# Gate rows by DMA for more items of two mixture-of-experts layers

### Which function is being tuned?

```python
an = _rmsnorm(attn_out, gamma2)                       # 128 features a token
shared = gelu(an @ sh_w1 + sh_b1) @ sh_w2 + sh_b2
aff = softmax(an @ router_w + router_b)               # 31 experts
topv, topi = top_k(aff, 3)
gates = sum(one_hot(topi, 31) * topv[..., None], axis=-2)
h = gelu(einsum('bsd,edh->besh', an, re_w1) + re_b1)  # every expert, every token
routed = einsum('bse,besh,ehd->bsd', gates, h, re_w2) + einsum('bse,ed->bsd', gates, re_b2)
return shared + routed + an + attn_out
...
x = x + 0.5 * ffn(layernorm(x)); x = x + retention(layernorm(x)); x = x + 0.5 * ffn(layernorm(x))
```

### What was edited?

The first item whose gate comes by DMA is item 8 instead of 10 in the first token half, and item 2 (item 34 of the layer) instead of 10 (item 42) in the second. The transfers of a layer go from 22 to 27, the `spread` matmuls from 18 to 8. The slots, the tables and the moments at which these are written stay as they are.

```diff
--- before.py
+++ after.py
@@ -147,7 +147,7 @@
 IN_TAIL = 2
 FIRST_RESIDUAL_AFTER = {3 + 2 * i: i for i in range(4)}
 SPREAD_FIRST = 6
-ROWS_FROM = 10
+ROWS_FROM = (8, 2)
 OUT_AFTER = ITEMS + 14
 NEXT_YT, NEXT_Z = ITEMS + 1, ITEMS + 8
 BY_TOKEN = 4
@@ -325,7 +325,8 @@
         logits_ps = (four[1], proj_ps)
         gT_ps = (pt_ps[0][0:PARTS * SLOT, 0:SEQ], proj_ps[0:PARTS * SLOT, 0:SEQ])
         gate_rows = slice(2 * SLOT, 3 * SLOT)
-        row_groups = [(e, e + 1) for e in range(ALL_ITEMS) if e % ITEMS >= ROWS_FROM and e % 2 == 0]
+        by_rows = lambda e: e % ITEMS >= ROWS_FROM[e // ITEMS]
+        row_groups = [(e, e + 1) for e in range(0, ALL_ITEMS, 2) if by_rows(e)]
         group_of = {e: j for j, group in enumerate(row_groups) for e in group}
         row_slots = [PT_all[:, j * T:(j + 1) * T] for j in range(3)] + [C[:, j, :] for j in range(HP)]
 
@@ -361,7 +362,6 @@
         item = lambda e: (e // ITEMS, e % ITEMS)
         routed = lambda e: (e // ITEMS) * EXPERTS + e % ITEMS - 1
         gate_ps = lambda e: four[2 + routed(e) % 2][:, 0:SEQ]
-        by_rows = lambda e: e % ITEMS >= ROWS_FROM
 
         by_token = lambda layer, e: layer == FFN1 and e >= ALL_ITEMS - BY_TOKEN
         y_last_ps = [bank[:, 0:P] for bank in (proj_ps, pt_ps[0])]
@@ -424,7 +424,7 @@
         g_ready, gT_acc, gT_out = signal("g_ready", CB), signal("gT_acc", CB), signal("gT_out", CB)
         gF_out = signal("gF_out", CB)
         h_acc, h_out = signal("h_acc", ALL_ITEMS), signal("h_out", ALL_ITEMS)
-        gb_acc, hg_out = signal("gb_acc", CB * (ROWS_FROM - 1)), signal("hg_out", CB * EXPERTS)
+        gb_acc, hg_out = signal("gb_acc", sum(ROWS_FROM) - CB), signal("hg_out", CB * EXPERTS)
         ex_out = signal("ex_out", ALL_ITEMS - CB)
         y_acc, y_out, yt_acc = signal("y_acc", CB), signal("y_out", CB), signal("yt_acc", CB)
 
@@ -597,13 +597,13 @@
             def rows(layer):
 
                 for j, group in enumerate(row_groups):
-                    if group[0] == ROWS_FROM:
+                    if group[0] == ROWS_FROM[0]:
                         table_out(layer, 0)
                         sp.wait_ge(s_table, 16 * (CB * (layer // FFN1) + 1))
                         sp.wait_ge(c_acc.sem, c_acc.at(layer, UNITS))
                     if j == 3:
                         sp.wait_ge(o_acc.sem, o_acc.at(layer, CB))
-                    if group[0] == ITEMS + ROWS_FROM:
+                    if group[0] == ITEMS + ROWS_FROM[1]:
                         table_out(layer, 1)
                         sp.wait_ge(s_table, 16 * (CB * (layer // FFN1) + 2))
                     slots = row_slots
@@ -1765,7 +1765,7 @@
                     dve.wait_ge(h_out.sem, h_out.at(layer, e + 1))
                     dve.tensor_tensor(hsb[e % NH], hsb[e % NH], row_of(layer, e), ALU.mult).then_inc(hg_out.sem, 1)
                     return
-                dve.wait_ge(gb_acc.sem, gb_acc.at(layer, (e // ITEMS) * (ROWS_FROM - 1) + e % ITEMS))
+                dve.wait_ge(gb_acc.sem, gb_acc.at(layer, (e // ITEMS) * (ROWS_FROM[0] - 1) + e % ITEMS))
                 dve.wait_ge(h_out.sem, h_out.at(layer, e + 1))
                 dve.tensor_tensor(hsb[e % NH], hsb[e % NH], gate_ps(e), ALU.mult).then_inc(hg_out.sem, 1)
```

### What does the profiler show before the change?

The page is one execution under the profiler, slowest core; times in us unless marked ns, Lnnn a source line. Parts: engine busy times, 40 slices in busy tenths (PEclk is TensorE's granted clock), DMA queues, the critical chain, the costliest instruction groups (busy, mean ns, idle before and its releaser), DMA issues.

```text
span 322.2 us, 6895 instructions; the slowest of 8 cores (321.4 to 322.2 us)
## 1 busy us (share of the span) xinstructions
PE 306.7 (95%) x2300; PEld 261.4 (81%) x2300; DVE 229.9 (71%) x739; ACT 223.4 (69%) x621; POOL 159.6 (50%) x253
## 2 busy tenths in 40 slices
PE   7777999999999999999999889899999999999996
PEld 7645777787899999997889778677778789999996
DVE  3999888865479838849799468998984645763552
ACT  3767878959896666537466767688885987656562
POOL 2247988976234622114177732798997623140000
PEclk9999999999999999999999999999999999999999
DMA  6981545252468049200000000222220005803740
GB/s 140 243 261 42 173 152 154 97 169 83 115 121 244 0 66 284 84 0 0 2 1 2 2 0 34 81 86 83 82 78 24 2 2 104 260 1 102 103 177 16
DMA packets 18434, 29.54 MB, mean 92 GB/s; under 512 B 3040, under 2 KB 6112, under 8 KB 18272
## 3 DMA queue, kind: packets, MB, share of 16 engines
q1 hardware_dynamic: 18400, 29.11, 32.4%
HBM read 22.15 MB, written 0.39 MB: 70 GB/s over the span
## 4 chain that ended last, share of the span: by engine, by line
PE 73%; DVE 13%; ACT 5%; POOL 3%; issue 2%; DMA 2%; SPq 1%; DVEq 0%
PE scores L1072 10%; PE bank L1072 9%; PE transposes L1306 9%; PE bank L1306 8%; PE scores L1130 6%; PE transposes L1072 6%; PE transposes L1148 5%; PE bank L1105 5%; PE bank L1161 5%; DMA G<-in_wv 2%; PE bank L1162 2%; DVE E L1674 1%; ACT G L856 1%; PE scores L1283 1%; PE scores L1134 1%
## 5 line engine op out<-in xcount | busy, mean ns | idle before, releaser
L856 ACT ACTIVATE G<-scores,negm 128x128 f32<-128x128 f32 (+1 forms) x128 | 52.2, 421 | 20.4 <-DVE negm L1709 12.4
L725 POOL TENSOR_SCALAR G<-G,rinv 128x128 f32<-128x128 f32 (+1 forms) x128 | 52.9, 433 | 11.0 <-DVE rinv L1702 10.9
L932 ACT ACTIVATE V<-scores,c_cols 128x256 f32<-128x256 f32 x86 | 40.0, 475 | 20.5 <-PE scores L1072 20.3
L1766 DVE TENSOR_TENSOR V<-V,C 128x256 f32<-128x256 f32 x64 | 30.6, 497 | 11.2 <-ACT V L932 7.0
L1072 PE MATMUL scores<-actH,hi_rew 128*128 128x256 f32 x84 | 37.3, 444 | 0.0
L1306 PE MATMUL transposes<-V,c_rew 128*128 128x256 f32 x124 | 37.0, 380 | 0.0
L684 POOL TENSOR_TENSOR E<-E 128x512 f32<-128x512 f32 x25 | 32.9, 1315 | 3.4 <-DMA E<-E 2.6
L1130 PE MATMUL scores<-E 64*128 64x128 f32 (+1 forms) x256 | 29.6, 349 | 3.7 <-POOL E L687 1.9
L1306 PE MATMUL bank<-V,c_rew 128*128 128x256 f32 x116 | 32.6, 379 | 0.0
L932 ACT ACTIVATE V<-transposes,c_cols 128x256 f32<-128x256 f32 x42 | 20.0, 476 | 13.4 <-PE transposes L1072 13.4
L843 ACT ACTIVATE PT<-transposes 128x768 f32<-128x768 f32 x32 | 26.2, 819 | 2.0 <-PE transposes L1148 2.0
(11 more groups left out here) (330 smaller groups left out, 903.6 us busy)
## 6 DMA issues: line engine op xcount, KB each, us to landing
C<-gates SPq DMA_DIRECT2D x32, 256.0 KB, 8.5
E<-E SPq DMA_DIRECT2D x50, 128.0 KB, 2.1
PT<-gates SPq DMA_DIRECT2D x12, 256.0 KB, 6.1
staged<-in_rew SPq DMA_DIRECT2D x7, 256.0 KB, 6.8
c_rew<-in_rew SPq DMA_DIRECT2D x7, 256.0 KB, 3.0
c_decay<-in_decay SPq DMA_DIRECT2D x1, 1024.0 KB, 7.3
G<-in_wv SPq DMA_DIRECT2D x2, 256.0 KB, 6.3
c_ow<-in_ow SPq DMA_DIRECT2D x1, 512.0 KB, 7.7
```

Source lines behind the costliest of these rows:

```text
L725: last = pool.tensor_scalar(w, w, rinv[:, n % NPB, q, h:h + 1], 1.0, ALU.mult, ALU.mult)
L856: last = act.activation(prob[:, u % NPB, h, a:b], S[u % 2][:, h, a:b], ACT.Exp, bias=negm[:, u % 2, q, h:h + 1], scale=-1.0 if layer == FF ...
L932: act.activation(hsb[e % NH], h_ps(e), ACT.Gelu, bias=col("shb1") if k == 0 else col("reb1", k - 1)).then_inc(h_out.sem, 1)
L1766: dve.tensor_tensor(hsb[e % NH], hsb[e % NH], row_of(layer, e), ALU.mult).then_inc(hg_out.sem, 1)
```

### How fast was the old version?

| | |
|---|---|
| time, median of 3 runs | 325.08 us (324.3 to 325.45) |
| profiled execution: its time | 324.0 us |
| profiled execution: span of the slowest core | 322.2 us (321.4 to 322.2 over the cores) |
| granted TensorE clock, every core | 1.000 |
| busy in the span: PE, DVE, ACT, POOL | 95%, 71%, 69%, 50% |
| `spread` matmuls (L1283) | 36 |
| row transfers of 256 KB (L615) | 44 |
| chain that ended last, by engine | PE 73%, DVE 13%, ACT 5%, POOL 3%, issue 2%, DMA 2% |

### Did it help?

The edit cost 1.2% of the run time.

The changed kernel takes 328.5 us (median of 6, 328.12 to 329.06) against 324.89 us before: a ratio of 1.0119, 95% interval 1.0107 to 1.013. It is slower by 1.2%. One of the six executions before was in the chip's slow state (367.25 us) and counts in the median of 324.89 us, but not in the ratio.

The account below looks back on a forecast made before the run. TensorE was taken to bound the expert items, at full clock: 325.1 - 2.4 (dropped spreads) + 0.9 (router wait) + 0.1 (second-half wait) = 323.7 us, put at 323.5 as part of the first wait may be swallowed; range 322.4 to 324.7.

Parts of the forecast that it names:

- What a dropped spread is worth: Expert items of both feed-forward layers: each spread matmul costs TensorE 0.12 us, so dropping 20 takes 2.4 us off.
- The wait in front of FFN0's router: FFN0's first half: VectorE waits 0.9 us for rows at item 8, delaying the router's input; costs TensorE about 0.9 us.
- The first landing in FFN0's second half: First row lands 4.4 us after issue, at 120.2 us; item 34 ready at 120.6, TensorE waits about 0.1 us.
- Later pairs land faster than TensorE consumes them: FFN0's second half, rows after the first: they arrive faster than TensorE uses them, so no further wait was counted.
- No wait in FFN1, the last feed-forward layer: FFN1's transfers land earlier relative to their use than FFN0's, so no wait was expected there.
- The way to the other side: Second halves' first rows land 1 us later, VectorE slows beside GpSimd; waits eat 2.4 us or more: 325.5 us.

### Why was the prediction wrong?

Forecast was 323.5 us, faster; measured is 328.5 us, slower by 1.2%. The main cause: in the second token half the gate row of item 34 comes only after the gates' table has been written and read back, and on one core of each neighbouring pair it lands at 121.4 to 122.0 us in the first feed-forward layer, after TensorE wants its product (at about 120.6 us on core 5). VectorE, which stands up to 6.1 us (7.6 us in the last layer) in front of that row, has then lost the lead that everything behind it needed. With the second half's rows fetched early from the other half's table, with as many transfers and as few spreads, the kernel took 322.77 us, 0.44% faster than before; with only the second half's part of the change it took 328.37 us, as slow as with all of it.

- **What a dropped spread is worth: right.** 0.12 us for each of 20 was read from the starts of items. On core 0 the last stretch, from the second table of the last layer to the end, lost 8 spreads and had no wait: it is 0.93 us shorter, 0.12 us each. With the rows in time 1.4 us of the 2.4 were there (0.44% by the ratio), beside a wait in front of the router of up to 1.0 us.
- **The wait in front of FFN0's router: right.** Forecast 0.9 us, measured 1.0 to 1.1 us on three of the eight cores and 0.5 us or less on the others. With the first half's part alone the kernel took 324.96 us, ratio 1.0019.
- **The first landing in FFN0's second half, forecast to cost 0.1 us: the step that failed first.** The forecast took the 4.4 us from issue to landing of one core. The same trace had 3.2 to 5.1 us over the cores, and the slowest core sets the time. After the change the late cores have 4.6 to 5.6 us (up to 6.4 us with the second half's part alone), and TensorE waits 0.7 to 1.1 us there.
- **"Later pairs land faster than TensorE consumes them": not on every core.** On core 0 the third pair (items 38 and 39) was usable at 124.76 us, 3.2 us after the first, no faster than the 3.1 us that TensorE takes for four items, and VectorE stood another 1.73 us for it (1.44 us on core 3). On the slowest core, core 5, it was there 2.0 us after the first and cost VectorE only 0.33 us. Before, VectorE began item 42 at 123.06 us, as TensorE began item 36, six items behind; then came the normalised x, which TensorE transposes before item 40. With the lead gone that transposition waits, 1.0 to 2.1 us on the late cores and 0.2 to 1.5 us on the others. This wait was in no term of the sum.
- **No wait in FFN1, the last feed-forward layer: wrong on two cores.** Before, all cores were within 1 us of each other there, and rows came in time for TensorE. Now the neighbours are 1.2 to 5.3 us apart. Core 5 issues its first row at 294.26 us, while core 4's transfers (first issue at 293.03 us) are in flight; it lands 7.3 us later, and TensorE waits 2.6 us. On core 7 it waits 1.0 us; on the other six it has no such wait.
- **The clock: in no term.** After a wait of 2 to 3 us the granted clock was 0.50 (1.2 GHz) for some 3.4 us on cores 0 and 5, 1.6 to 1.7 us lost each time. Core 3 waited 2.1 us too and stayed at 1.00; what decides between the two is not shown. Core 3 still ended 4.1 us later than before, so the clock adds to the loss on some cores and is not its cause. The Trainium skill says on its page TensorE: Matmul & The Clock Gate, Part 1, that the array's default state is the throttled one and that activity releases it; the trace of cores 0 and 5 agrees, 0.50 after the wait and 1.00 again behind some 3 us of matmuls.
- **The way to the other side was named**, 1 us later landings in both layers and 325.5 us, but sized without VectorE's lead, the clock and the pairs: the latest of the first rows landed 1.3 us later in the first layer (122.0 in place of 120.7 us), and the time was 328.5 us.

The sum for the slowest core, core 5, from the starts of the same instructions in both traces: in FFN0's second half, item 33 starts 0.5 us earlier than before and item 40 1.9 us later. TensorE's two waits in between are 1.08 and 0.97 us, and cost 1.25 us each by the distance of starts. In FFN1, from the table's write to the end, it is 3.4 us longer: 2.6 us of wait, 1.6 us of slow clock, less 0.95 us for 8 spreads, make 3.25.

Why one core of a pair? When a first row was issued alone and waited for, it landed in 3.1 to 3.9 us on all cores in the first layer, against 3.5 to 5.6 us with nine more transfers of 256 KB put in flight behind it by each core. In the last layer two of the rows issued alone took 5.2 us; their cores had no other row in flight, but their neighbours did. With only four at a time both neighbours had 4.2 to 5.3 us in the first layer, and the cores of a pair were 0.5 to 3.6 us apart in place of 3.1 to 6.0. This reads as follows, and the reading is not proved: the core that issues first has its rows first, and its neighbour's wait in its traffic; and since a late core issues later still in the next layer, the delay grows or is at least kept. The Trainium skill, page HBM Reference, section Specifications (TRN2), says that the two cores of a pair share the bandwidth of one HBM domain. The trace agrees in that exactly one core of each pair is late in the changed kernel, and that a first transfer lands later beside the bursts of both (5.0 against 3.1 us on core 0). With the second half's part alone both cores of one pair had their first row late (121.9 and 122.4 us), so it is not always one. Which resource is shared, the HBM or something on the way, stays open: no run here tells them apart.

### What carries over to other kernels?

Before a consumer is moved to data that arrives by DMA earlier in an in-order program, compare the landing with the use on every core, not on the slowest of the profile before, and take the latest. Then count who has a lead: an engine that is not the bottleneck but six items ahead is a reserve, and a wait that uses it up shows at the next thing it owes, here a transposition eight items on. A spread that costs 0.12 us of a full TensorE is cheap beside a wait of 2 us and the slow clock that can follow it; moving the first use by four items (from item 34 to 38, the first half as before) took the whole loss away and still gained nothing.

### What did the runs show of the hardware?

- A first row transfer of 256 KB took 3.1 to 3.9 us alone in the first layer, and 7.3 us when its core issued 1.2 us behind its neighbour's burst (core 5 in the last layer), while on a core 5.3 us behind it took 3.4 us again (core 0 there). In all four pairs of the changed kernel the core that issued later also waited longer from issue to landing in the first layer (5.0 against 3.5, 4.6 against 3.5, 5.1 against 3.8, 5.6 against 4.4 us). The distances go by each core's own clock.
- The same wait of 2.14 us was followed by a granted clock of 0.50 for 3.4 us on one core (14 matmuls) and by 1.00 on another (24 matmuls in as long).
- A difference of 0.9 us between cores 0 and 1 when the table of FFN0's second half was written (114.64 and 113.78 us) had grown to 5.3 us by the first table of FFN1 (270.87 and 265.56 us).
- A VectorE multiplication that reads both operands from SBUF took 1.4 to 1.5 us in place of 0.42 while GpSimd worked on a 128x512 subtraction (before, 96.47 us beside 96.42 us). So did the normalised x in front of the transposition (two halves, 1.54 us on core 0 beside such a subtraction, 0.59 us on core 1, where GpSimd had ended it). Before, it took 1.56 us too, within VectorE's lead; after, it stands inside the 2.14 us wait.
